# VectorE's pairs of products behind the first fold of a chunk instead of ahead of it

**Profiler page.** One profiled execution on the slowest core, in us unless ns is written; L12 is line 12 of the kernel. 1 busy time (PEld: TensorE's weight loads), 2 busy tenths in 40 slices (PEclk: granted clock), 3 DMA queues, 4 the chain that ended last, 5 costly groups with the idle time before them and its releaser, 6 DMA issues.

```text
span 1316.0 us, 26691 instructions
## 1 busy us (share of the span) xinstructions
PE 1271.8 (97%) x5632; PEld 989.4 (75%) x5632; DVE 1154.7 (88%) x3072; ACT 858.9 (65%) x2890; POOL 1019.3 (77%) x867
## 2 busy tenths in 40 slices
PE   1899999999999999999999999999999999999999
PEld 1577777777777777777777777777777777887777
DVE  3698899999999999999999999999999998877664
ACT  2566776666766667666766667666676666666562
POOL 7898888888888878888888878888788887653441
PEclk9999999999999999999999999999999999999999
DMA  6353222222222222222222222222222222220000
GB/s 188 87 188 94 54 67 71 71 59 63 63 49 59 68 71 64 61 59 50 58 68 71 63 60 59 49 59 68 71 64 61 58 52 56 69 55 16 4 4 2
DMA packets 136340, 84.03 MB, mean 64 GB/s; under 512 B 94175, under 2 KB 104671, under 8 KB 135968
## 3 DMA queue, kind: packets, MB, share of 16 engines
q1 hardware_dynamic: 125984, 80.28, 22.3%
q0 software_dynamic: 10240, 2.64, 2.7%
HBM read 76.31 MB, written 3.94 MB: 61 GB/s over the span
## 4 chain that ended last, share of the span: by engine, by line
PE 82%; DVE 10%; issue 5%; POOL 3%; DVEq 1%; DMA 1%; ACT 0%; SPq 0%; POOLq 0%
PE Y L856 19%; PE Y L858 19%; PE Y L857 19%; PE pX L740 8%; DVE acc L500 6%; PE pP L764 5%; PE pG L752 5%; DVE prod L457 2%; POOL rows L376 2%; PE pX L735 1%; PE pX L736 1%; PE pX L737 1%; DVE prodL L464 1%; PE pP L806 1%; PE pG L764 1%
## 5 line engine op out<-in xcount | busy, mean ns | idle before, releaser
L658 ACT ACTIVATE scaled<-Y,eT 128x128 f32<-128x128 f32 x2560 | 732.2, 371 | 406.3 <-PE Y L858 395.5
L500 DVE SCALAR_TENSOR_TENSOR acc<-Y,eT,acc 128x128 f32<-128x128 f32 x2560 | 700.8, 339 | 113.4 <-PE Y L858 97.8
L856 PE MATMUL Y<-k1H,xH 128*128 128x512 f32 x1280 | 596.0, 466 | 10.9 <-DVE acc L500 8.4
L408 POOL TENSOR_TENSOR acc<-acc,scaled 128x512 f32<-128x512 f32 x384 | 500.3, 1303 | 122.7 <-ACT scaled L658 113.4
L858 PE MATMUL Y<-k1H,xL 128*128 128x512 f32 x1280 | 502.9, 393 | 0.0
L857 PE MATMUL Y<-k1L,xH 128*128 128x512 f32 x1280 | 501.9, 392 | 0.0
L376 POOL DMA_INDIRECT rows<-in_table,idx x300 | 320.9, 1070 | 49.9 <-issue 25.0
L856 PEld LDWEIGHTS Y<-k1H,xH 128*128 128x128 f32 x1280 | 241.5, 189 | 93.6 <-DVE acc L500 27.8
L857 PEld LDWEIGHTS Y<-k1L,xH 128*128 128x128 f32 x1280 | 242.4, 189 | 70.7 <-issue 31.8
L858 PEld LDWEIGHTS Y<-k1H,xL 128*128 128x128 f32 x1280 | 240.4, 188 | 55.2
L404 POOL TENSOR_TENSOR acc<-scaled 128x512 f32<-128x512 f32 x128 | 167.8, 1311 | 91.3 <-ACT scaled L658 90.1
(11 more groups left out here) (81 smaller groups left out, 455.5 us busy)
## 6 DMA issues: line engine op xcount, KB each, us to landing
prod<-e SPq DMA_DIRECT2D x224, 240.0 KB
eRep<-e SPq DMA_DIRECT2D x32, 240.0 KB
rows<-in_table,idx POOLq DMA_INDIRECT x300
eBlk<-eT SPq DMA_DIRECT2D x256, 10.0 KB
e<-rows SPq DMA_DIRECT2D x192, 20.0 KB
G<-in_k SPq DMA_DIRECT2D x1, 2560.0 KB, 11.5
mixed<-e SPq DMA_DIRECT2D x64, 40.0 KB
k<-in_k SPq DMA_DIRECT2D x1, 2560.0 KB
```

The costliest lines, as they stand in the source:

```text
L408: pool.tensor_tensor(total, total, scaled[:, i, :], ALU.add).then_inc(add_done, 1)
L500: dve.scalar_tensor_tensor(total, Y[s % RING][:, q * H:(q + 1) * H], eT[:, g % 2, c, m:m + 1], total, ALU.mult, ALU.add).then_inc(stt_done, 1)
L658: o = act.activation(scaled[:, a, q * H:(q + 1) * H], Y[s % RING][:, q * H:(q + 1) * H], ACT.Copy, scale=eT[:, g % 2, c, m:m + 1])
L856: pe.matmul(y_, xH[:, half, x], k1H[:, w], start=True, stop=False)
```

**Starting point.**

- time, median of 3 runs: 1317.11 us (1315.74 to 1317.6)
- profiled execution: its time, its span: 1317.84 us, 1316.0 us
- TensorE matmuls busy: 1271.8 us (97%)
- VectorE busy: 1154.7 us (88%)
- ScalarE busy: 858.9 us (65%)
- GpSimd busy: 1019.3 us (77%)
- folds on VectorE (line 500): 2560 x 339 ns, 700.8 us
- products on VectorE (line 457): 224, 177.5 us
- VectorE idle ahead of folds, ended by TensorE's bank: 97.8 us, 151 times
- weight loads of line 856 idle, ended by a fold: 27.8 us, 59 times
- mean granted TensorE clock: 0.999 of full speed

**Task.**

```python
e = jnp.stack([tbl_f[ids[:, f]] for f in range(40)], axis=1)   # (1024, 40, 16), float32
x = x0 = e
for k in (k0, k1, k2):                 # (128, 40, 40), (128, 128, 40), (128, 128, 40)
    x = jnp.einsum('bhd,bmd,ohm->bod', x, x0, k)
    outputs.append(jnp.sum(x, axis=-1))
h = jnp.concatenate([z, dense_ctx], axis=1)
h = jnp.maximum(h @ W_top1 + b_top1, 0.0)
h = jnp.maximum(h @ W_top2 + b_top2, 0.0)
y = h @ W_top3
```

**Modification.** Blocks 1 to 6 are made in pairs ahead of steps 3, 13 and 23 instead of 1, 11 and 21, and block 0 of the group after the next ahead of step 33 instead of 31. In the first group of all, which has its own lists, nothing is changed, and neither is any other engine's program.

```diff
-
-AHEAD_AT = 31
-PRODUCT_AT = [None, 1, 1, 11, 11, 21, 21]
+AHEAD_AT = 33
+PRODUCT_AT = [None, 3, 3, 13, 13, 23, 23]
```

**Forecast.** TensorE was taken to bound the kernel, its matmuls busy 97% of the span, VectorE 88%. From 1317.1 us, minus 6 won at first folds, plus 1.5 of costs: about 1312.5 us, range 1304 to 1320.

**Effect.** Run time stayed within half a per cent, up by 0.19%.

The changed kernel takes 1319.22 us (median of 20 runs, 1316.81 to 1321.95); the kernel before, in 20 runs beside it, 1317.54 us. The ratio is 1.0019, 95% interval 1.0012 to 1.0025: slower by 1.7 us, where 1312.5 us were forecast.

A forecast was written before the change was run, and what follows sets the result against it.

The forecast's parts named there:

- win 6 us: At first folds, started about 2 us earlier: a bit under half of 14 us of weight-load waits won, 6 us.
- the first folds' long waits: Weight loads waiting for first folds: about half of 27.4 us, 14 us, put there; the change takes those waits away.
- the order moves a margin and not a rate: VectorE's order around folds: no work removed, no idle time from 670.30 to 676.9, so only a margin moves.
- the wait for GpSimd: At the first fold: GpSimd's last addition ends at 574.99, the sum near 574.3; up to 0.7 us lost in that chunk.
- the pair under an addition: Pair of products at 583.91: 1.28 us, to fall under GpSimd's addition, where a pair took 1.94, 0.66 us more.
- The rival that the forecast named: Lost 0.7 us uses up VectorE's idle time; TensorE waits 0.2 us at 31 groups' second folds: 1323 us; slower 0.23.
- the charge of 1.5 us: Cost of the first fold's wait for GpSimd and the slowed pair, after VectorE's idle time takes up most: 1.5 us.
- VectorE's idle time ahead of folds, 0.65 us a wait: Ahead of VectorE's folds: 97.8 us idle in 151 waits, 0.65 us each, said to take up most of both costs.
- the stretch that it read: VectorE from 670.30 to 676.9 us, around a long first-fold wait: said to have no idle time there.
- after sum, fold and both products, as before: The second fold: its place in VectorE's order unchanged, with TensorE wanting that bank two steps later; no separate size given.

**Why the prediction was wrong.**

**The main cause.** The forecast was that VectorE's products, made behind the first fold of a chunk (its first accumulation into `acc`) and not ahead of it, would free TensorE's bank earlier and win 6 us, less 1.5 us for new costs. That bank does come free earlier. But the first fold, and the products behind it, are now tied to GpSimd, and TensorE's stall comes back one fold later. In the chunk where TensorE stalls longest the first fold now waits 0.94 us for GpSimd's last addition, and the pair of products takes 3.49 us beside the next additions where it took 2.06. Together that is 0.94 + 1.43 = 2.37 us more ahead of the second fold. The matmuls stand still there for 1.50 us, in place of 0.26 and 0.88 us at two first folds. So nothing is won in the middle of the kernel: six tiles take 923.98 us, before 924.00. Over the kernel the matmuls wait for folds 10.2 us and not 8.4, and the difference stands in the first tile (4.2 and 2.6 us), where the stalls have moved to second folds as well.

That this tie to GpSimd took the gain is shown by two kernels in which VectorE's folds have an accumulator of their own, so that none waits for GpSimd (its sums are left out of the result). There the changed order is 8.1 us faster than the order of before (1307.30 and 1315.39 us), and the matmuls wait for folds 0.4 us and not 7.8. With the tie in place the changed order is 1.7 us slower.

**What was right.** That the first folds' long waits would go, and what they come to: of the weight loads' waits, 15.7 us stood at first folds in waits of 0.5 us or more (about 14 us forecast), and none of these is left. That the order moves a margin and not a rate: moving the second product of each pair on, behind the second fold, cut the long wait of the weight loads from 2.33 to 0.64 us and took 1312.46 us, with VectorE just as busy (1173.4 and 1173.1 us). The margin counts only while VectorE is short of time: with GpSimd's additions cut to a quarter of their columns, its sums left out, and VectorE 82% busy, the two orders took 1299.89 and 1300.41 us. Both costs were named in advance: the wait for GpSimd (up to 0.7 us forecast, 0.81 and 0.94 measured) and the pair under an addition (1.94 us forecast, 2.00 and 2.36 in one steady group). The rival that the forecast named was right that the wait for GpSimd would bring the stall back at a second fold and keep no gain. Its form and its 1323 us were off: not 0.2 us in each of 31 groups, but one stall of the matmuls, of about 1.50 us, in five of the eight tiles, and shorter ones in the first.

**The step that failed** is the charge of 1.5 us for these two costs, on the ground that VectorE's idle time ahead of folds, 0.65 us a wait, takes up most of them. That is a mean of the whole kernel. In a steady tile (478.1 to 631.5 us) VectorE idles 7.1 us ahead of folds, and 4.4 of it stands in the two groups in which no weight load waits for a fold. In the stretch with the stall it has none: from 649.95 to 657.1 us its instructions follow one another. There every added microsecond ahead of a fold can become TensorE's. The forecast had itself said, of the stretch that it read, that VectorE has no idle time there; it used the two facts in different terms of the sum and never put them together. Two further things belong to it:

- The forecast took the second fold to come "after sum, fold and both products, as before". The list is the same, the time isn't: 6.48 us from the sum's start to the second fold, before about 4.0 (649.95 to 652.92, and a fold of about 1.05).
- The pair's cost was read from one pair beside one addition. Where two additions follow closely it took 3.49 us. Over the kernel the products cost 55.3 us more, and the low parts of the split blocks, which stand beside GpSimd's additions for less of their time, 33.2 us less, 22.1 us more together (the engine's busy time as a whole rose by 18.4 us).

The Trainium skill, "SBUF — State Buffer", section "SBUF: two separate sides", says that VectorE and GpSimd share one port pair as an exclusive lock: of a VectorE instruction with two inputs in SBUF and a GpSimd instruction that reads SBUF, the one that starts first holds the pair to its end and the other stands still. The traces agree in kind: a product reads two such inputs and went from 0.68 us to 2.08 us beside an addition, while the folds, with one input in PSUM, kept 339 ns. They don't bear out who goes first: that product is recorded as starting 0.2 us ahead of the addition (670.17 and 670.39), and yet it was the slow one.

**What stays open.** How the loss divides between the wait and the slowing. Filling the wait with one product of each pair took it away, but that product ran at 2.08 us where TensorE stalled longest, and the time came to 1316.48 us, no gain shown over the kernel before. Giving VectorE its own accumulator took the wait away and 25.1 us of slowing with it (products and low parts together). Cutting GpSimd's additions took away both. No run dropped one with the other left as it was. Nor was it tried to make GpSimd's last addition end sooner: ahead of it GpSimd ran with pauses of 0.16 us at most, and one of its gathers of embedding rows (0.96 us) stood between the last two additions. And why the stalls of the first tile grow, where the middle tiles stay equal, is not traced.

**What to carry to other kernels.**

Work ahead of a wait may be hiding it. Before moving an engine's side work from ahead of a dependent instruction, look up when that instruction's other inputs are ready; here GpSimd's result came 0.7 us after the point to which the fold was moved. Then look at what the moved work will stand beside, and price both in the stretch that is short of time, not by the mean of the kernel. If a ring of buffers is held by several consumers in turn, spread side work singly between them, behind the first: the pair's products behind the first and the second fold gained 4.4 us, both behind the first lost 1.7, and one ahead of the first and one behind it gained nothing that the runs show (1316.48 us beside 1317.82).

**What the runs showed that was not expected.**

- Work that starts right behind a wait for another engine can start together with that engine's next instruction: in two chunks the pair starts 0.03 and 0.04 us behind an addition. With the wait, products cost 232.8 us in the changed order; without it, the same order with the same additions, 194.5 us. That the common start is the reason is not shown: with one product ahead of the first fold no fold waits in the middle of the kernel, and the products cost 242.0 us.
- Making GpSimd's additions a quarter as wide, with its sums off the path, gave 7.4 us more (1307.30 to 1299.89 us), though GpSimd was busy only 81% of the span before the cut (49% after it) and the matmuls waited for folds only 0.4 us. Most of it, 5.8 us in the profiled executions, stands in the first tile.
- The profile put the 0.94 us wait down to TensorE's matmul. The last addition's end, 0.15 us ahead of the fold, tells that it was GpSimd.
